# Routed experts in five groups of units, expert numbers packed for TensorE, and a new order of steps

## The chip, the core and the metric

The kernel runs on one NeuronCore of one Trainium2 chip. The metric is the device time of one execution in microseconds (us), as the median of several runs. Five engines work beside each other, each with a queue of its own that it works through in order, and they meet only at semaphores: TensorE (PE; its weight loads are shown as PEld), VectorE (DVE), ScalarE (ACT), GpSimd (POOL) and SyncE (SP). Here SP issues plain DMAs and POOL issues gathers, scatters and adding DMAs.

## The reference

Two layers on 2 x 2048 tokens of width 256, all in float32. The first layer is a gated linear attention with 16 heads and a dense feed-forward block. The second is a gated linear attention with 4 heads and a mixture of experts. The change touches the mixture alone:

```python
logits = x @ router_weight.T                      # 8 experts
scores = sigmoid(logits); choice = scores + correction_bias
# the better of two groups of four experts, then the two best experts in it
topk_idx = top_k(masked, 2); topk_w = scores at topk_idx, divided by their sum
g = x @ w_gate[e]; u = x @ w_up[e]; y = (silu(g) * u) @ w_down[e]     # width 128 inside
out = x_in + sum over the two experts of topk_w * y + shared expert(x)
```

## The kernel before

The 4096 tokens are eight units (u = 0 to 7) of 512. A unit passes through the first layer in the first 586 us of the span, and through the second layer in rounds: round r runs the attention of unit r+1 beside the mixture of unit r. After the attention of unit 7 there is a last stretch, the tail, with only mixture work.

**The mixture of a unit** (letter `b` in the order tables): `ln`, `xn`, `xT` normalise and transpose the unit; `rt` is the router's product and `route` the choice of two experts on DVE; `ps` counts on TensorE where in its expert's list each token stands; `slots` turns that into row numbers; `scat0` to `scat3` scatter the tokens' rows from SBUF to `rows_in` in HBM, sorted by expert (L1321, two indirect DMAs each). `g`, `h`, `D` are the shared expert.

**The routed experts** (letter `k`, in the tail also `K`) work on a pair of units at a time. `tab` (`table_dve`) makes from the counts a table in SBUF: for each block of 128 rows the number of its expert and the row at which it begins. How many blocks each expert needs is only known on the chip, so a pair always runs the most that can occur, 23 blocks, two to a step, 12 steps. A step i has six parts: `L` loads two blocks from `rows_in` (SP, L1356); `X` transposes them (L1371); `G` multiplies by gate and up weights (12 matmuls, since every float32 product is three matmuls of split halves, L305 to L307); `H` transposes the result (L1387); `Y` multiplies by the down weight (6 matmuls); `S` stores two blocks to `rows_out` (SP, L1358). Between them ACT copies or splits what TensorE wrote (`blk_xh` L1411, silu L1112 to L1116, `blk_hh` L1424, the copy of Y into `hfull` L1428) and DVE makes the low halves and the products (`blk_xl` L1438, `blk_s` L1444 and L1446, `blk_hl` L1449).

The place of a block's weights in SBUF depends on its expert. TensorE therefore reads the number into a register ahead of each block in `G` (L1377) and again in `Y` (L1391):

```python
v = pe.value_load(tab[0:1, q % 2, 0, b:b + 1], min_val=0, max_val=(NE - 1) * EXPERT)
... mh[:, bass.ds(v + c, GU)], ml[:, bass.ds(v + c, GU)] ...
```

**The combination** (letter `z`, in the tail also `Z`): POOL gathers for 128 tokens the two result rows each (`zg`, L1477, two indirect DMAs), DVE weights and adds them (`zc`, L1494 and L1496), POOL adds them to the output in HBM by an adding DMA (`za`, L1483). A gather may start when the last stores of its pair have landed. Units 0 to 5 take turns in three row buffers, units 6 and 7 have one each per 128 tokens.

**The attention of the next unit** (letter `a`, steps 2 to 14, `c` its first steps for the unit after): `a2` to `a6` are projections, `a7` to `a12` with `o0` to `o3` the recurrence, `a13` transposes its result (L821, waits for a product `t` of POOL, L1058), `c1` transposes the next unit (L390 on `xn_a`), and `a14` is the output projection (`gh,oh`). Some letters stand for nothing on some engines (`c0` on TensorE and POOL, `a12` on TensorE, `a2` to `a4` and `a11` on POOL).

The order of all this on each engine is written out by hand in the tables `ORDER`: `l1s` for rounds 0 and 1 (no routed experts yet), `l1e` and `l1o` for even and odd rounds (first and second half of a pair's steps), `tail` for the end. In the tail 6 steps of pair 2 and the 12 steps of pair 3 remain, and all eight `z` of pair 2 and eight `Z` of pair 3.

Of the kernel before, what the change touches and what calls it, by code (L numbers as in the profile page):

```python
# [33 lines left out]
def layout(parts):  # L34
    at, out = 0, {}
    for name, cols in parts:
# [8 lines left out]
                      ("w1", KT * F1), ("w2", NF * D)])  # L45
GU, EXPERT = 2 * IE, KT * 2 * IE + D
# [9 lines left out]
                      ("block", 24)])  # L56
# [15 lines left out]

SLOTS = 2 * UT
NBLOCK = (2 * SLOTS + NE * (P - 1)) // P
NSTEP = (NBLOCK + 1) // 2


ROWS = (NE - 1) * SLOTS + (NBLOCK - SLOTS // P) * P


def step_blocks(i):
    return [b for b in (2 * i, 2 * i + 1) if b < NBLOCK]


def step_dmas(q, i):

    same = [j for j in range(NSTEP) if j % 2 == i % 2]
    return q * sum(len(step_blocks(j)) for j in same) + sum(len(step_blocks(j)) for j in same if j <= i)
# [29 lines left out]
def build(nc, x, wm1, wm2, wg, wgk, small, scratch, rows_in, rows_out, out):  # L118
# [5 lines left out]
    with ctx:  # L124
# [74 lines left out]
        tab = sb("tab", [1, 2, 2, 24], i32)  # L199
# [49 lines left out]
        class Use:  # L249
# [3 lines left out]
            def __init__(self, kind, u, name):  # L253
                n, names = RING[kind], USES[kind]
                i = names.index(name)
                before = NU * len(USES["ffn"]) // n if kind == "blk" else 0
                self.n = before + u * (len(names) // n) + i // n
# [806 lines left out]
        def moe_pe(pe, U, s):  # L1064
# [24 lines left out]
            elif s == "ps":  # L1089
# [3 lines left out]
                pe.matmul(use.ps[:, 0:(NT + 1) * NE], col("one", 1).to_broadcast([P, P]), flat(pre[:, u % 2, :, :]),  # L1093
# [51 lines left out]
        ROUTE = (26, 27)  # L1145
        PLACE = (6, 7)

        def route_dve(dve, u):
# [4 lines left out]
            n = [u // 2 * sum(ROUTE) + u % 2 * ROUTE[0]]  # L1153
# [36 lines left out]
            q, r = u // 2, u % 2  # L1190
# [24 lines left out]
            assert n[0] == u // 2 * sum(ROUTE) + (sum(ROUTE) if r else ROUTE[0]), n[0]  # L1215
# [3 lines left out]
        def slots_dve(dve, u):  # L1219

            q, r = u // 2, u % 2
            use = Use("moe", u, "ps")
            use.filled(dve)
            if r:
                dve.tensor_copy(counts, use.ps[0:1, NT * NE:(NT + 1) * NE]).then_inc(S("moe_cnt"), 1)
# [12 lines left out]
        TAB = 9  # L1238

        def table_dve(dve, q):  # L1240
# [16 lines left out]
            if q >= 2:  # L1257
                Use("blk", q - 2, f"Y{NSTEP - 1}").filled(dve)
                for i in range(2):
                    dve.wait_ge(S(f"yst{i}"), 16 * step_dmas(q - 2, NSTEP - 2 + i))  # L1260
# [10 lines left out]
            dve.tensor_scalar(tab[:, q % 2, 0, :], eb, float(EXPERT), None, ALU.mult).then_inc(S("moe_tab"), 1)  # L1271
            dve.scalar_tensor_tensor(out=tab[:, q % 2, 1, :], in0=eb, scalar=float(SLOTS), in1=at_, op0=ALU.mult,
                                     op1=ALU.add).then_inc(S("moe_tab"), 1)
            assert n[0] == (q + 1) * TAB

        def moe_dve(dve, U, s):
# [20 lines left out]
            elif s == "tab" and u % 2:  # L1297
                table_dve(dve, u // 2)
# [7 lines left out]
        def moe_pool(pool, U, s):  # L1306
# [4 lines left out]
            elif s[:-1] == "scat":  # L1311
                j = int(s[-1])
                pool.wait_ge(S("moe_slot"), u + 1)
                if j == 0:
                    pool.wait_ge(S("clear"), 16 * 2 * (NU - 2))
                    if u >= 4:
                        for i in (NSTEP - 2, NSTEP - 1):
                            Use("blk", u // 2 - 2, f"X{i}").filled(pool)
                for k in range(2):
                    index = slot[:, u // 2 % 3, u % 2, k, j:j + 1]  # L1320
# [18 lines left out]
        def blk_sp(sp, U, s):  # L1339
# [554 lines left out]
```

## Time and profile before

| | |
|---|---|
| median of 3 runs | 1223.58 us (1221.12 to 1225.96) |
| the profiled execution's own time | 1225.25 us |
| its span, first to last instruction | 1223.5 us |
| mean granted TensorE clock over the span | 0.888 of full speed |

The page of the profile gives busy times, the span in 40 slices and the chain of waits that ended last. The trace behind it is asked in five ways here: busy time of each engine in given stretches (windows); one line's or one tile's instructions; what an engine waited for; the chain in order of time; and the timeline of an engine. "Issue" as the cause of idle time means that the engine waited for nothing that the profile shows as work: its own sequencer was at register or semaphore instructions.

### The profile page before, as it was taken

The numbers are of one execution on the slowest core, as the hardware profiler recorded it, in microseconds if no ns is written. First come the engines' busy times: TensorE is split into PE (matmuls) and PEld (weight loads), VectorE is DVE, ScalarE is ACT, GpSimd is POOL, SyncE is SP. The second block draws the span as 40 slices with busy tenths as digits, with TensorE's granted clock in tenths as the row PEclk, the third lists the DMA queues.
The fourth block names the chain that finished last, engine by engine and source line by source line (L and its number), as shares of the span: only waits on it lengthen the run. The fifth ranks groups of instructions, "written<-read, shape, count | busy, mean of one in ns | idle before, by whom it ended". The sixth has DMA issues, their size and how long they took to land. (4 is left out here: it accounts for less than half of the span.)

```text
span 1223.5 us, 20702 instructions
## 1 busy us (share of the span) xinstructions
PE 991.8 (81%) x7028; PEld 775.5 (63%) x7028; DVE 764.6 (62%) x1637; ACT 504.3 (41%) x903; POOL 431.3 (35%) x395
## 2 busy tenths in 40 slices
PE   5689999999999999796777789898889898777740
PEld 4366767676757576674666667776677686656530
DVE  4885757575757664645566687676877778742332
ACT  4363535353535353472414154354435453433420
POOL 1224242424151515061242414044652455432226
PEclk9899999999999999797778799798788989976775
DMA  3160706070606000310010122114342143433435
GB/s 139 62 224 2 241 2 232 3 241 2 241 2 232 2 36 2 103 45 21 17 52 18 52 70 95 61 49 138 86 131 57 57 121 87 125 126 111 101 82 99
DMA packets 83396, 109.01 MB, mean 89 GB/s; under 512 B 6880, under 2 KB 71264, under 8 KB 83296
## 3 DMA queue, kind: packets, MB, share of 16 engines
q1 hardware_dynamic: 72544, 86.71, 21.3%
q0 software_dynamic: 10752, 20.98, 7.2%
q8 instruction: 61, 1.00, 0.3%
q14 instruction: 39, 0.32, 0.1%
HBM read 37.41 MB, written 70.25 MB: 88 GB/s over the span
## 5 line engine op out<-in xcount | busy, mean ns | idle before, releaser
L763 POOL TENSOR_TENSOR hl<-hfull,hh 128x512 fp32r<-128x512 f32 x64 | 82.0, 1283 | 89.7 <-ACT hh L735 89.6
L667 DVE TENSOR_TENSOR am<-psA,sm 128x1024 f32<-128x1024 f32 x64 | 76.6, 1217 | 57.5 <-PE psA L532 51.6
L305 PE MATMUL psB<-mh,blk_xh 128*128 x184 | 67.6, 367 | 37.3 <-DVE blk_xl L1438 23.9
L758 POOL TENSOR_TENSOR x<-x,sm 128x1024 f32<-128x1024 f32 x8 | 22.4, 2805 | 212.3 <-DVE xn_b L358 212.3
L688 POOL TENSOR_TENSOR qx<-qp,sm 128x512 f32<-128x512 f32 x64 | 66.2, 1041 | 58.0 <-DVE qp L649 34.0
L305 PEld LDWEIGHTS psB<-mh,blk_xh 128*128 128x128 f32 x184 | 42.8, 232 | 51.4 <-issue 50.7
L305 PE MATMUL psB<-mh,hh 128*128 128x256 f32 x256 | 72.8, 284 | 0.0
L1321 POOL DMA_INDIRECT rows_in<-xn_moe,slot x64 | 63.5, 992 | 22.3 <-issue 17.3
L307 PE MATMUL psB<-mh,hl 128*128 128x256 f32 x256 | 71.2, 278 | 0.0
L306 PE MATMUL psB<-ml,hh 128*128 128x256 f32 x256 | 71.2, 278 | 0.0
L305 PE MATMUL psB<-xh_b,mh 128*128 128x512 f32 x128 | 53.9, 421 | 16.9 <-DVE xl_b L417 16.9
L730 ACT ACTIVATE hfull<-psB,sm 128x512 f32<-128x512 f32 x64 | 43.8, 685 | 57.2 <-PE psB L307 35.6
L1112 ACT ACTIVATE blk_s<-psB 128x256 f32<-128x256 f32 (+1 forms) x48 | 18.0, 374 | 119.4 <-PE psB L307 119.4
L1030 POOL TENSOR_TENSOR vgap<-vgap,sm 128x1024 f32<-128x1024 f32 x8 | 17.1, 2142 | 138.3 <-ACT qx L921 138.3
L532 PE MATMUL psA<-qx,kf 64*128 64x512 f32 x256 | 65.5, 629 | 0.0
L1444 DVE TENSOR_TENSOR blk_s<-blk_s,psB 128x256 f32<-128x256 f32 (+1 forms) x48 | 19.5, 407 | 69.9 <-ACT blk_s L1116 69.9
L307 PE MATMUL psB<-mh,blk_xl 128*128 x184 | 60.8, 331 | 0.0
L306 PE MATMUL psB<-ml,blk_xh 128*128 x184 | 60.8, 331 | 0.0
L305 PEld LDWEIGHTS psB<-mh,hh 128*128 128x128 f32 x256 | 48.0, 187 | 6.7 <-issue 6.7
L1058 POOL TENSOR_TENSOR t<-t,vgap 128x512 f32<-128x512 f32 x16 | 21.2, 1327 | 87.7 <-DVE t L1008 87.7
L307 PE MATMUL psB<-xh_b,ml 128*128 128x512 f32 x128 | 51.5, 402 | 0.0
L306 PE MATMUL psB<-xl_b,mh 128*128 128x512 f32 x128 | 51.2, 400 | 0.0
(322 smaller groups left out, 3227.8 us busy)
## 6 DMA issues: line engine op xcount, KB each, us to landing
rows_in<-zero_rows SPq DMA_DIRECT2D x4, 3072.0 KB, 12.3
rows_out<-zero_rows SPq DMA_DIRECT2D x4, 3072.0 KB, 20.7
blk_x<-rows_in SPq DMA_DIRECT2D x92, 128.0 KB, 2.1
rows_out<-hfull SPq DMA_DIRECT2D x92, 128.0 KB, 1.7
rows_in<-zero_rows SPq DMA_DIRECT2D x2, 2944.0 KB, 11.5
rows_out<-zero_rows SPq DMA_DIRECT2D x2, 2944.0 KB, 19.3
x<-in_x SPq DMA_DIRECT2D x8, 512.0 KB, 4.1
between<-x SPq DMA_DIRECT2D x8, 512.0 KB, 2.7
```

Of the source, the lines that this page charges most:

```text
L305: pe.matmul(psum, wh, xh, start=first, stop=False, skip_group_check=True)
L306: pe.matmul(psum, wh, xl, start=False, stop=False, skip_group_check=True)
L307: return pe.matmul(psum, wl, xh, start=False, stop=last, skip_group_check=True)
L532: last = pe.matmul(use.ps[:, g, :], kf[rows, hf, c * P:(c + 1) * P], qx[rows, c % 2, :], start=True, stop=True)
L667: dve.tensor_tensor(am[:, 2 * (c % 2):2 * (c % 2) + 2, :].rearrange("p g (h t) -> p (g h) t", h=4), use.ps.rearrange("p g (h t) -> p (g h) ...
L688: pool.tensor_tensor(heads(qx[:, c % 2, :]), bc(qp0[:, hf, c * P:(c + 1) * P], 1, [P, 4, P]), bc(col("hm16", 4), 2, [P, 4, P]), ALU.mult). ...
L730: act.activation(hfull[:, j % 2, :], use.ps, ACT.Gelu, bias=col("b1", NF)[:, j:j + 1])\
L758: pool.tensor_tensor(x1[:, p, :, :], x1[:, p, :, :], bc(col("b2", D), 1, [P, NT, D]), ALU.add)\
L763: pool.tensor_tensor(hl[:, j, :], hfull[:, j % 2, :], hh[:, j, :], ALU.subtract)\
L1058: pool.tensor_tensor(o, o, gate1[:, 2 * i:2 * i + 2, :], ALU.mult).then_inc(S("l1_on"), 1)
L1321: pool.indirect_dma_start(rows_in[u // 2 % 2], bass.IndirectOffsetOnAxis(ap=index, axis=0), moe_xn[j], None).then_inc(S("scat"), 16)
L1444: dve.tensor_tensor(to, to, gu[:, :, 0:IE], ALU.mult).then_inc(S("blk_g"), 1)
```

## The change

- **Groups.** Routed experts work on five groups: units (0,1), (2,3), (4,5), then unit 6 and unit 7 alone. A single unit needs at most 15 blocks in 8 steps. In all there are 3 x 23 + 2 x 15 = 99 blocks in 52 steps, where there were 4 x 23 = 92 in 48. The tail now holds 6 steps of pair (4,5) (`k`), 8 of unit 6 (`K`) and 8 of unit 7 (`J`), with combinations `z` (eight), `Z` (four) and `Y` (four).
- **Packed expert numbers.** `table_dve` packs the numbers of eight blocks into one word, three bits each (two DVE instructions more per table). TensorE reads one word for eight blocks and takes a block's number out of it by a shift, a mask and a product on the register.
- **Order.** All of `l1s`, `l1e`, `l1o` and `tail` are written anew. In the table for TensorE these lines show it; the other engines follow suit.

```diff
+GROUPS = [(0, 1), (2, 3), (4, 5), (6,), (7,)]
-NBLOCK = (2 * SLOTS + NE * (P - 1)) // P
-NSTEP = (NBLOCK + 1) // 2
+NBLOCK = [(TOPK * len(us) * UT + NE * (P - 1)) // P for us in GROUPS]
+NSTEP = [(n + 1) // 2 for n in NBLOCK]
...
-            dve.tensor_scalar(tab[:, q % 2, 0, :], eb, float(EXPERT), None, ALU.mult).then_inc(S("moe_tab"), 1)
-            dve.scalar_tensor_tensor(out=tab[:, q % 2, 1, :], in0=eb, scalar=float(SLOTS), in1=at_, op0=ALU.mult,
+            dve.scalar_tensor_tensor(out=tab[:, q % 2, 0:24], in0=eb, scalar=float(SLOTS), in1=at_, op0=ALU.mult,
                                      op1=ALU.add).then_inc(S("moe_tab"), 1)
+            dve.wait_ge(S("moe_tab"), 2 * q + 1)
+            link(dve.tensor_tensor(st, eb, col("octal", 24, 1), ALU.mult))
+            link(dve.tensor_reduce(at_[:, 0:3], st.rearrange("p (a b) -> p a b", b=8), axis=AX.X, op=ALU.add))
+            dve.tensor_copy(tab[:, q % 2, 24:27], at_[:, 0:3]).then_inc(S("moe_tab"), 1)
...
+        def expert(pe, q, b):
+
+            if (q, b // 8) not in experts:
+                experts[q, b // 8] = pe.value_load(tab[0:1, q % 2, 24 + b // 8:25 + b // 8], min_val=0,
+                                                   max_val=8 ** 8 - 1)
+            return (experts[q, b // 8] >> (3 * (b % 8)) & (NE - 1)) * EXPERT
...
-                    v = pe.value_load(tab[0:1, q % 2, 0, b:b + 1], min_val=0, max_val=(NE - 1) * EXPERT)
+                    v = expert(pe, q, b)
...
             "l1s": {
-                "pe": "a2 bxT a3 brt a4 a5 c0 bg a6 a7 a8 bps a9 o0 a10 o1 a11 a12 o2 o3 a13 bD c1 a14",
+                "pe": "a2 c0 bxT a3 a4 brt bg a5 a6 a7 bps a8 a9 o0 a10 o1 a11 o2 o3 a12 bD a13 c1 a14",
...
             "l1e": {
-                "pe": "a2 a3 c0 kX0 a4 a5 bxT kG0 kX1 brt kH0 kG1 kY0 a6 kX2 bg kH1 kG2 a7 a8 kY1 kX3 kH2 a9 kG3 "
-                      "kY2 kX4 a10 o0 o1 bps kH3 kG4 a11 o2 kY3 kX5 kH4 o3 bD kG5 a12 kY4 kX6 a13 kH5 c1 a14",
+                "pe": "kX0 a2 kG0 a3 a4 kX1 a5 bxT kH0 kG1 kY0 kX2 brt a6 kH1 bg a7 kG2 kY1 a8 kX3 kH2 kG3 kY2 a9 "
+                      "o0 kX4 a10 o1 kH3 bps a11 o2 o3 kG4 bD a12 c0 kY3 kX5 kH4 a13 kG5 c1 kY4 kX6 a14 kH5",
...
             "l1o": {
-                "pe": "a2 kG6 kY5 a3 kX7 bxT kH6 a4 kG7 brt kY6 a5 a6 kX8 kH7 bg kG8 a7 kY7 kX9 a8 kH8 a9 bps kG9 "
-                      "a10 o0 kY8 c0 o1 a11 kX10 kH9 bD a12 o2 kG10 o3 kY9 kX11 kH10 a13 kG11 c1 kY10 kH11 a14 "
-                      "kY11",
+                "pe": "kG6 a2 kY5 kX7 a3 bxT kH6 a4 kG7 brt kY6 a5 kX8 kH7 bg a6 kG8 bps kY7 a7 a8 kX9 kH8 a9 kG9 "
+                      "o0 kY8 kX10 a10 o1 kH9 kG10 a11 a12 o2 kY9 bD kX11 o3 kH10 kG11 kY10 a13 kH11 kY11 c0 c1 "
+                      "a14",
```

The other edits (`row_at`, `stored_rows`, `step_dmas`, `Use` and the waits that name a pair) put groups where pairs stood. A load, a store, a gather and a step's products are as before.

**TensorE, one block of G in an even round.** Before, the block begins with a load from the table, a range check and the sum of an address:

```order
L1377 TENSOR_LOAD tab
L1377 ISA x2
L305 ISA
L305 MATMUL psB<-mh,blk_xh 128x256
L306 REGISTER_ALU
L306 MATMUL psB<-ml,blk_xh 128x256
```

Now, in the same round, with line numbers that have grown by 9 (L314 is L305):

```order
L314 REGISTER_ALU x2
L314 ISA
L314 MATMUL psB<-mh,blk_xh 128x256
L315 REGISTER_ALU
L315 MATMUL psB<-ml,blk_xh 128x256
```

The table load and the range check are gone from the block; two register operations stand in their place (and in Y none, only the sum of the address). Over the program TENSOR_LOAD on TensorE falls from 184 to 13.

**TensorE, the end of an even round** (`sm,t` is `a13`, `xn_a` is `c1`, `gh,oh` is `a14`). Before:

```order
L1371 MATMUL psB<-sm,blk_x 128x128 x4
L821 MATMUL psA<-sm,t 128x128 x8
L1387 MATMUL psB<-sm,blk_s 128x128 x2
L390 MATMUL psA<-sm,xn_a 128x128 x8
L305 MATMUL psA<-gh,oh 128x256
```

Now, from `a13` to the first of G5, and from the last of G5 on:

```order
L1408 MATMUL psB<-sm,blk_s 128x128 x2
L830 MATMUL psA<-sm,t 128x128 x8
L314 REGISTER_ALU x2
L314 ISA
L314 MATMUL psB<-mh,blk_xh 128x256
```

```order
L316 MATMUL psB<-mh,blk_xl 128x256
L399 MATMUL psA<-sm,xn_a 128x128 x8
L314 ISA
L314 MATMUL psB<-mh,blk_hh 128x256
```

G5 moved from ahead of `a13` to behind it, and Y4 and X6 from ahead of it to behind `c1`, in front of `a14`. In odd rounds it went the other way: G11 and Y10 stood behind `a13` and now stand ahead of it.

**POOL, the end of the program.** Before, eight combinations (16 gathers) stand behind the last store, and then their adding DMAs:

```order
L1483 DMA out<-ktok 128x256
L1477 DMA am<-rows_out,slot 128x256 x8
L1477 DMA gg<-rows_out,slot 128x256 x2
L1483 DMA out<-xn_b 128x256
L1477 DMA gg<-rows_out,slot 128x256 x2
L1477 DMA kf<-rows_out,slot 128x256 x4
```

Now the four of unit 6 (`am`) come earlier, with their adding DMAs, and the four of unit 7 (`gg`, `kf`) alone are last:

```order
L1503 DMA out<-am 128x256 x3
L1497 DMA gg<-rows_out,slot 128x256 x4
L1497 DMA kf<-rows_out,slot 128x256 x2
L1503 DMA out<-st 128x256
L1497 DMA kf<-rows_out,slot 128x256 x2
L1503 DMA out<-gg 128x256 x2
L1503 DMA out<-kf 128x256 x2
```

Behind the last store stand 8 gathers and 5 adding DMAs where there were 16 and 10.

## Rows read from the trace of the kernel before

**Rows 1.** Windows: stretch, its length, busy us (instructions) by engine, clock, DMA

```profile
586.00:712.00 126.00, 97.26 (x425) 79.31 (x426) 80.90 (x228) 37.90 (x75) 40.72 (x34) 0.78 0.10 35
712.00:1055.00 343.00, 297.35 (x1686) 249.55 (x1685) 257.72 (x666) 158.52 (x344) 149.12 (x132) 0.89 0.31 91
1055.00:1098.00 43.00, 31.24 (x173) 25.67 (x173) 22.84 (x79) 17.63 (x42) 11.04 (x12) 0.85 0.36 104
1098.00:1184.00 86.00, 59.25 (x275) 48.92 (x275) 28.00 (x64) 30.97 (x72) 22.10 (x22) 0.72 0.39 100
1160.00:1177.00 17.00, 9.88 (x58) 7.11 (x58) 7.31 (x18) 7.64 (x18) 6.05 (x6) 1.00 0.40 93
1184.00:1223.50 39.50, 0.23 (x2) 0.00 (x0) 6.97 (x16) 0.39 (x1) 24.73 (x26) 0.50 0.47 93
```

**Rows 2.** Chain in order of time, one step of the tail: start us, us, what

```profile
1121.47 0.57 PE psB L305
...
1126.06 0.42 issue
...
1126.53 0.60 ACT blk_xh L1411
...
1127.16 0.70 DVE blk_xl L1438
1127.86 0.89 issue
1128.75 0.38 PE psB L305
```

**Rows 3.** One line's instructions: sequencer work of L1377, L305, L306 (ns min/median/max)

```profile
L1377 PEldq TENSOR_LOAD <-tab x92: 295/302/618, 713.1 to 1177.0; - x92
L1377 PEldq FUSED_REGOPS  x92: 151/151/165, 713.6 to 1177.4; - x92
...
L305 PEldq FUSED_REGOPS  x276: 46/46/46, 713.9 to 1183.1; - x138
...
L306 PEldq ALU_OP  x276: 32/32/42, 714.1 to 1183.2; - x138
```

**Rows 4.** What TensorE waited for, 712 to 1055: us, times, longest

```profile
PE psB L305 <- issue: 12.4, 34, 0.7
PE psB L305 <- DVE blk_xl L1438: 7.2, 5, 2.2
PE psA L305 <- DVE xl_a L417: 2.9, 2, 1.5
PE psB L1371 <- DMA blk_x<-rows_in: 2.7, 2, 1.5
PE psA L390 <- DVE xn_moe L358: 2.5, 2, 1.3
PE psA L390 <- DVE ol L1015: 2.5, 2, 1.5
```

**Rows 5.** What TensorE waited for, 1055 to 1184

```profile
PE psB L305 <- issue: 12.7, 24, 2.1
PE psB L305 <- DVE blk_hl L1449: 1.6, 1, 1.6
```

**Rows 6.** Timeline of TensorE, tail: start, us, instruction, idle before and its end

```profile
1051.11 0.28 PE L305 MATMUL psB<-mh,blk_xh 128*128 x1
...
1099.78 0.58 PE L305 MATMUL psB<-mh,blk_xh 128*128 x1 [0.43 <-issue]
...
1164.15 0.38 PE L305 MATMUL psB<-mh,blk_xh 128*128 x1 [1.51 <-DVE blk_xl L1438]
...
1171.37 0.38 PE L305 MATMUL psB<-mh,blk_xh 128*128 x1 [2.09 <-issue]
...
1183.82 0.41 PE L307 MATMUL psB<-mh,blk_hl 128*128 x1
```

**Rows 7.** Timeline of POOL, the end

```profile
1187.84 1.05 POOL L1477 DMA_INDIRECT am<-rows_out,slot  x1 [15.60 <-issue]
1189.19 0.98 POOL L1477 DMA_INDIRECT am<-rows_out,slot  x1 [0.30 <-issue]
...
1208.10 0.95 POOL L1477 DMA_INDIRECT kf<-rows_out,slot  x1 [0.31 <-issue]
1209.05 2.81 POOL L1483 DMA_DIRECT2D out<-am  x3
```

**Rows 8.** Timeline of DVE: the last product of the combination

```profile
1211.24 0.48 DVE L1496 SCALAR_TENSOR_TENSOR kf<-kf,wk 128x256 f32<-128x256 f32 x1
```

**Rows 9.** Timeline of DVE: its part of `bD`, in the tail

```profile
1084.96 1.27 DVE L1304 TENSOR_TENSOR x<-x,psA 128x512 f32<-128x512 f32 x2
```

**Rows 10.** What TensorE waited for in round 0, 586 to 647.5

```profile
PE psA L821 <- POOL t L1058: 4.1, 1, 4.1
PE psA L305 <- DVE xl_b L417: 2.5, 1, 2.5
```

More of the change, by code:

```diff
@@ L45 @@
                       ("w1", KT * F1), ("w2", NF * D)])
+TOPK = 2
 GU, EXPERT = 2 * IE, KT * 2 * IE + D
@@ L253, in __init__ @@
             def __init__(self, kind, u, name):
+                if kind == "blk":
+                    i = NU * len(USES["ffn"]) + 4 * sum(NSTEP[:u]) + block_uses(NSTEP[u]).index(name)
+                    self.n, self.ps = i // 3, psB[:, i % 3, :]
+                    self.full, self.free = f"full_B{i % 3}", f"free_B{i % 3}"
+                    return
                 n, names = RING[kind], USES[kind]
                 i = names.index(name)
-                before = NU * len(USES["ffn"]) // n if kind == "blk" else 0
-                self.n = before + u * (len(names) // n) + i // n
+                self.n = u * (len(names) // n) + i // n
                 ahead = [x for x in names if x[0] == "x" and names.index(x) % n == i % n]
@@ L1152, in route_dve @@
             scf = flat(sc[:, :, :])
-            n = [u // 2 * sum(ROUTE) + u % 2 * ROUTE[0]]
+            n = [sum(ROUTE + PLACE[v] for v in range(u))]
             def mark(ins):
@@ L1214, in route_dve @@
             dve.tensor_tensor(w, w, bc(dn[:, 0, :], 1, [P, 2, NT]), ALU.mult).then_inc(S("moe_wk"), 1)
-            assert n[0] == u // 2 * sum(ROUTE) + (sum(ROUTE) if r else ROUTE[0]), n[0]
+            assert n[0] == sum(ROUTE + PLACE[v] for v in range(u + 1))
         counts = t1[0:1, 1, 488:496]
         def slots_dve(dve, u):
-            q, r = u // 2, u % 2
+            q, r = GROUP[u], PLACE[u]
             use = Use("moe", u, "ps")
             use.filled(dve)
-            if r:
+            if u == GROUPS[q][-1]:
                 dve.tensor_copy(counts, use.ps[0:1, NT * NE:(NT + 1) * NE]).then_inc(S("moe_cnt"), 1)
@@ L1257, in table_dve @@
             if q >= 2:
-                Use("blk", q - 2, f"Y{NSTEP - 1}").filled(dve)
-                for i in range(2):
-                    dve.wait_ge(S(f"yst{i}"), 16 * step_dmas(q - 2, NSTEP - 2 + i))
+                Use("blk", q - 2, f"Y{NSTEP[q - 2] - 1}").filled(dve)
+                for i in (NSTEP[q - 2] - 2, NSTEP[q - 2] - 1):
+                    stored_rows(dve, q - 2, i)
             link(dve.tensor_tensor(over, bc(counts, 2, [1, NE, NE]), bc(col("rows", NE, 1), 1, [1, NE, NE]), ALU.is_gt))
@@ L1604, in rounds @@
                 edge(b, "stored", unit(NU - 2))
-            def pair(q):
-                return (q,) if 0 <= q < NU // 2 else None
             def sparse_rounds(name):
                 edge("l1", "rounds", None)
-                for r in range(NU - 1):
-                    more = {"k": ("blk", pair(r // 2 - 1)), "z": ("comb", pair(r // 2 - 2) if r % 2 == 0 else None)}
-                    run(beside(name, "l1", unit(r + 1), "moe", unit(r), unit(r + 2) if r + 2 < NU else None,
-                               "l1s" if r < 2 else "l1o" if r % 2 else "l1e", more))
-                q = NU // 2 - 1
-                more = {"k": ("blk", pair(q - 1)), "z": ("comb", pair(q - 1)), "K": ("blk", pair(q)),
-                        "Z": ("comb", pair(q))}
-                run(beside(name, "l1", None, "moe", unit(NU - 1), None, "tail", more))
+                for r, (table, work) in enumerate(ROUNDS):
+                    more = {c: (kind, None if q is None else (q,)) for c, (kind, q) in work.items()}
+                    run(beside(name, "l1", unit(r + 1) if r + 1 < NU else None, "moe", unit(r),
+                               unit(r + 2) if r + 2 < NU else None, table, more))
             edge("l0", "start", None)
```

119 lines of the change are left out of this document (63 added, 56 removed), and 76 rows, old and new, of the table ORDER.

## The prediction

> **What bounds the kernel now.** I read the windows first [rows 1]. In rounds 2 to 6 (712 to 1055 us) TensorE is busy 297.35 of 343 us, and no other engine comes near. So it is the bound there, and what can be won is its idle 45.6 us, or its clock (0.89). In rounds 0 and 1 (586 to 712) it idles 29 us, on the attention's chain of steps. From 1055 on nothing is full: TensorE 59 of 86 us, DVE 28, ACT 31. That stretch is a loop of waits, one turn per step, and the chain in order of time shows a turn [rows 2]: from G at 1121.47 to the next G at 1128.75, products until 1126.06, then 0.42 us until ACT may take the transposes, 0.60 for the high half, 0.70 for the low half, and 0.89 "issue" before G's first matmul. After 1184 TensorE is done; POOL's gathers and adding DMAs make the last 39.5 us.
>
> What the "issue" is, the sequencer's instructions tell [rows 3]: a load from the table (302 ns), two checks (151 ns and less) and the sum of an address (46 ns), with the start of each between. It stands behind G's wait, since the first of them carries that wait, and ahead of every block of G and Y. In rounds 2 to 6 TensorE lost 12.4 us in 34 places to it [rows 4], from 1055 to 1184 12.7 us in 24 [rows 5], besides the 0.89 inside waits that are booked on `blk_xl`.
>
> **The packed numbers.** Two register operations of 32 ns and the address's 46 ns stand where load, checks and sum stood. Of the 0.89 us, 0.52 are the four instructions' own time, so starting them costs some 0.37, or 0.07 each; with two short ones in place of the load and the checks I get 0.45, a gain of 0.44 us per wait. The trace shows no block without a load. One bound is that nothing is gained, the other that all 0.89 go; 0.44 lies between, nearest to the instructions' own times.
>
> *Tail.* The twelve steps of pair 3 took from 1099.78 to 1184.2 [rows 6], 7.04 us each. The gain per step is 0.44 at G, and 0.4 from the gaps within G and Y (12.7 us over 18 steps are 0.7, of which I leave 0.3 for issue that is counted with the 0.44). So a step takes 6.2 us. It is not under 5.9, where the conversions alone would leave it, and not over 7.04.
>
> *Rounds 2 to 6.* 12.4 us of issue and 0.44 behind each of the five waits on `blk_xl`: 14.6 us. TensorE's other 33 us of waits stand on attention and conversions, and a gain just ahead of such a wait is lost in it. I take two thirds, -9.7; the bounds are 0 and -14.6.
>
> On this a rule bears. The trace shows a load ahead of a block with TensorE idle behind it, 34 times in rounds 2 to 6 [rows 4]. The Trainium skill ("Advanced Engine Details and Errata", Sequencer Loop) says that other engine instructions can be read and queued while a control instruction runs. By it the loads would be hidden behind queued matmuls and this term would be 0. The trace disagrees for matmuls whose address comes from the load.
>
> **The groups.** Seven more blocks, four more steps, all in the tail. K and J are 16 steps in place of 12: 16 x 6.2 = 99.2 us, less 1.3 because one more of them has a single block (half of G and Y); against 84.4 that is **+13.5**. The six steps of `k` ahead of them ran from 1051.11 to 1099.78 [rows 6], 8.1 us each, with unit 7's mixture between; 0.84 less each, and its count and down products now stand among K's steps, where waits cover them: **-6**. The wait for unit 7's routing and scatter is no danger: J needs them, and eight steps of K, some 50 us, stand ahead.
>
> At the end eight gathers go [rows 7]. Sixteen and one adding DMA took from 1187.84 to 1209.05; half of them take 10 us less. Behind the last gather, 10 adding DMAs become 5. The last of them waits for DVE's last product, which ended at 1211.72 [rows 8], 2.7 us behind the last gather. Of the 14.4 us from 1209.05 to the end I take 4 off; the bounds are 0 and -6. The end: **-14**. The tail in all: 13.5 - 6 - 14 = **-6.5**, and by the bounds of a step (22 steps) between -13 and +12.
>
> **The new order.** In even rounds G5, Y4 and X6 now stand behind `a13`, where TensorE waited for `ol` and `xl_a` (2.5 and 2.9 us in all, [rows 4]): -5.4, their place ahead of `a13` being filled by G4 and Y3. In odd rounds the filling left: G11 and Y10 stand ahead of `a13`, and Y11 now waits there for its own low half. That is one more wait on `xl_a` (1.5) and one on `blk_hl` (1.6, [rows 5]) in each of two rounds: +6.2. X0 leads the even rounds, ahead of `a2`; its rows come from SP behind the last store, 1.5 us late already [rows 4], and X0 now has less ahead of it: +0.7 twice, and attention queued behind it waits too. DVE does `bD` (1.3 us, [rows 9]) behind `a14`, ahead of the norm that `xn_moe` waits for: +1.3 twice. Together +4.8, bounds 0 and +10. What else the new order of the steps gives I can't count from rows.
>
> In rounds 0 and 1 `a4` stands ahead of `brt`, in the wait on `xl_b` (2.5 us), and `bD` ahead of `a13`, in the wait on POOL's `t` (4.1 us, [rows 10], and the same in round 1). At most -7; but DVE now does its part of `bD` before `ol`, and in round 1 the table too. I take **-4**; the other bound is 0. Scatters that moved ahead of POOL's product `t` fall into its idle time there.
>
> DVE's two more instructions per table cost nothing where 58 of 86 us are idle [rows 1]; in round 1 they are in the bound just given. SP's and POOL's further loads, stores, gathers lie beside the steps, as they do now.
>
> **The sum**, against the execution's own 1225.25 us: rounds 2 to 6 -9.7 + 4.8, rounds 0 and 1 -4, tail -6.5: -15.4, so 1209.9. The median of the runs lies 1.7 lower: 1208. I say **1207**, since what the order gives beside the waits that I priced is left out.
>
> **Rivals.**
> - *The loads are hidden in the rounds.* For it: 33 of 45.6 us of TensorE's waits there are not theirs. Then the first term is 0, and the order costs 4.8. 1223.6 + 4.8 - 4 - 6.5 is **1218**. Against it: TensorE is busy 87% there, and its issue gaps stand alone in 34 places.
> - *The step keeps its pace, and the tail is longer.* After the load goes, a step may be held by ACT, whose queue takes Y's copy ahead of X's split, and by TensorE at half clock. For it: between 1160 and 1177 the clock was at 2.4 GHz [rows 1], and a step took 7.2 us there (1164.15 to 1171.37, [rows 6]), no less than the mean of 7.04. With 7.04 us a step the tail is +12 in place of -6.5; the same cause leaves the rounds without gain, at +4.8 - 4: **1236**. It decides from 6.5 us a step on: there 22 steps eat what the end gives back. Against it: the 0.89 is on the chain in rows, in series with ACT and DVE.
> - *Full gain and a faster clock.* The clock was 0.72 from 1098 to 1184 and 0.89 in the rounds [rows 1], with TensorE's idle between the two. If fewer gaps keep it at 2.4 GHz, a step takes 5.9 us (tail -13), the rounds give all 14.6 with no price for the order, and rounds 0 and 1 give 7: **1190**. The Trainium skill ("TensorE: Matmul & The Clock Gate", The HAM clock gate) says that the half clock is the default and activity releases it; by that rule the gain feeds itself. The trace agrees in direction only: the emptier stretches have the lower clock.
> - That the change doesn't do what it says is out: the built program has 13 table loads on TensorE where 184 were.
>
> **How the numbers follow.** Chances: the forecast (1200 to 1215) 0.55, hidden loads 0.15, kept pace 0.1, full gain 0.2. The range takes in most of the first, second and fourth: **1190 to 1220**. A measurement of this kernel tells about 0.5% (6 us) from no change. Faster by more than that: the forecast, the full gain and a part of the hidden loads, 0.79; within it 0.13; slower 0.08.
>
> **What would show it.** In the trace of the changed kernel: issue between `blk_xl` and G's first matmul near 0.45 us, and issue ahead of G and Y in the rounds under 3 us; steps of K and J 6.2 us apart; first gather behind the last Y and the end some 21 to 22 us apart, not 35.7; waits on `ol` and `xl_a` gone in even rounds and grown in odd ones; `blk_x` waited for at the head of rounds 4 and 6, 2 us each. Wrong would be steps still 7 us apart with another wait in place of the load, or rounds of the same length with TensorE's idle time moved to attention.

## The result and the profile after

The changed kernel takes 1189.55 us (median of 4 runs, 1188.82 to 1192.48) where the kernel before takes 1222.42 (1221.12 to 1225.96). The ratio is 0.9724, 95% interval 0.9695 to 0.9754: 2.8% faster. The prediction said 1207, and its range ended at 1190.

The profiled execution of the changed kernel took 1189.98 us, its span is 1188.2. Windows of it, with the columns of [rows 1] (stretch, length, busy us and instructions of PE, PEld, DVE, ACT, POOL, granted clock, DMA share, GB/s): rounds 0 and 1, rounds 2 to 6, the steps of K and J in the tail, and the end.

```profile
574.50:699.00 124.50, 90.19 (x405) 69.49 (x405) 80.34 (x220) 35.64 (x70) 40.40 (x34) 0.80 0.09 34
699.00:1031.00 332.00, 282.80 (x1694) 240.84 (x1694) 269.69 (x685) 161.13 (x350) 145.22 (x128) 0.90 0.31 92
...
1071.50:1163.50 92.00, 63.14 (x372) 54.91 (x372) 42.42 (x109) 39.92 (x95) 42.24 (x44) 0.84 0.55 148
1163.50:1188.20 24.70, 0.03 (x1) 0.00 (x0) 3.59 (x8) 0.38 (x1) 12.80 (x13) 0.53 0.41 81
```

The same rounds 2 to 6 before, cut at the same place of a round (the first product `gh,oh` of `a14`):

```profile
699.00:1048.00 349.00, 303.28 (x1696) 254.25 (x1696) 260.57 (x670) 162.25 (x351) 145.54 (x129) 0.89 0.31 91
```

The rounds are 17 us shorter, but TensorE's idle time there grew, from 45.7 to 49.2 us. What shrank by 20.5 us is its *busy* time, with the same products to do. Counted in both traces from each product's start to its shown end or the next start, 15.7 us of the fall lie in the 516 products of G and Y and 4.4 in the other 1180; for those 4.4 the clock, which rose from 0.89 to 0.90, is the likely reason, not a shown one. My sum had looked for the gain in the idle time. The tail, against [rows 6, 7]: K and J take 5.75 us a step (92 us for 16), where pair 3 took 7.04.

A step of K in the changed kernel, from the chain in order of time (start us, us, what), to set beside [rows 2]:

```profile
1101.14 0.60 ACT blk_xh L1432
1101.77 0.70 DVE blk_xl L1459
1102.47 0.44 issue
1102.91 0.38 PE psB L314
...
1107.64 0.44 issue
1108.08 0.38 PE psB L314
```

The issue behind the low half is 0.44 us, where it was 0.89 and 0.45 was forecast. But this step takes 5.2 us, and I had held that none could be under 5.9.

What TensorE waits for in rounds 2 to 6 now (us, times, longest), to set beside [rows 4]:

```profile
PE psB L1408 <- DVE blk_s L1467: 13.5, 7, 3.8
PE psB L314 <- DVE blk_hl L1470: 7.5, 4, 2.4
PE psA L822 <- DVE am L1007: 6.4, 7, 1.6
PE accA L856 <- DVE t L1017: 6.3, 5, 1.5
PE psA L314 <- DVE xl_a L426: 4.6, 5, 1.4
PE psB L314 <- issue: 4.6, 7, 3.2
```

At the end POOL's first gather starts 3.6 us behind TensorE's last product, and from there to the end of the span it is 21.05 us, where it was 35.7 [rows 7]:

```profile
1167.15 1.06 POOL L1497 DMA_INDIRECT gg<-rows_out,slot  x1 [10.74 <-issue]
...
1177.20 1.19 POOL L1497 DMA_INDIRECT kf<-rows_out,slot  x1 [0.30 <-issue]
```

### The profile page after: what moved, and what is told of

Its sections match the earlier page's. It is cut to its first block, busy times and chain, and to the rows that moved or that the text cites. A ratio compares the mean times of both kernels' runs of the same rounds, so it can differ in the third digit from the quotient of the medians.

```text
span 1188.2 us, 20765 instructions
## 1 busy us (share of the span) xinstructions
PE 972.9 (82%) x7112; PEld 765.1 (64%) x7112; DVE 768.8 (65%) x1674; ACT 511.6 (43%) x927; POOL 431.2 (36%) x395
## 3 DMA queue, kind: packets, MB, share of 16 engines
q1 hardware_dynamic: 74560, 88.56, 22.1%
## 4 chain that ended last, share of the span: by engine, by line
PE 59%; DVE 24%; issue 7%; ACT 7%; POOL 2%; DMA 1%; SPq 0%; POOLq 0%; DVEq 0%; ACTq 0%
PE psB L314 9%; PE psB L315 8%; PE psB L316 7%; PE psA L314 6%; PE psA L315 5%; PE psA L316 5%; PE psA L541 5%; PE accA L560 3%; DVE t L633 2%; PE psA L399 2%; PE accA L565 2%; DVE blk_xl L1459 1%; DVE xn_a L367 1%; DVE gg L1031 1%; DVE st L999 1%
## 5 line engine op out<-in xcount | busy, mean ns | idle before, releaser
L314 PE MATMUL psB<-mh,blk_xh 128*128 x198 | 67.4, 340 | 23.4 <-DVE blk_xl L1459 14.2
L314 PE MATMUL psB<-mh,hh 128*128 128x256 f32 x256 | 73.5, 287 | 0.0
L314 PE MATMUL psB<-xh_b,mh 128*128 128x512 f32 x128 | 57.0, 445 | 17.2 <-DVE xl_b L426 17.2
L314 PEld LDWEIGHTS psB<-mh,blk_xh 128*128 128x128 f32 x198 | 42.9, 217 | 33.1 <-issue 32.9
L315 PE MATMUL psB<-ml,blk_xh 128*128 x198 | 61.9, 313 | 0.0
L316 PE MATMUL psB<-mh,blk_xl 128*128 x198 | 61.7, 311 | 0.0
L315 PE MATMUL psB<-xl_b,mh 128*128 128x512 f32 x128 | 55.0, 430 | 0.0
L316 PE MATMUL psB<-xh_b,ml 128*128 128x512 f32 x128 | 54.3, 425 | 0.0
L613 ACT ACTIVATE oh<-accA 128x512 fp32r<-128x512 f32 x16 | 9.4, 590 | 102.7 <-PE accA L565 102.7
L314 PEld LDWEIGHTS psB<-mh,hh 128*128 128x128 f32 x256 | 48.1, 188 | 6.7 <-issue 6.7
## 6 DMA issues: line engine op xcount, KB each, us to landing
rows_in<-zero_rows SPq DMA_DIRECT2D x4, 3072.0 KB, 12.7
```

What stands on the lines that cost most here:

```text
L314: pe.matmul(psum, wh, xh, start=first, stop=False, skip_group_check=True)
L315: pe.matmul(psum, wh, xl, start=False, stop=False, skip_group_check=True)
L316: return pe.matmul(psum, wl, xh, start=False, stop=last, skip_group_check=True)
```

## The experiments

All kernels in one table, each against runs of the kernel before on the same chip. All are edits of the changed kernel; where one is called the kernel before with something, groups, tables and tail are put back to the old ones in it. The kernel before had medians of 1222.2 to 1225.2 us on the chips used, so the ratios compare better than the medians. Stages are from the profiled execution, cut at `a14` as above; `k` is the part of the tail ahead of the first G of K, and "K" holds J where there is one. Stages are steady to some 4 us only: hoist and x_ahead have the same rounds 2 to 6, with 328.1 and 331.6.

| kernel | median us | ratio to before, 95% interval | rounds 0, 1 | 2 to 6 | k | K | end |
|---|---|---|---|---|---|---|---|
| before | 1222.4 | | 122.9 | 349.2 | 51.5 | 84.4 | 39.3 |
| changed | 1189.6 | 0.9695 to 0.9754 | 124.5 | 332.1 | 40.5 | 92.0 | 24.7 |
| loads_back | 1236.3 | 1.0072 to 1.0143 | 128.2 | 348.2 | 48.3 | 111.7 | 24.5 |
| old_order | 1185.7 | 0.9670 to 0.9725 | 122.7 | 325.3 | 42.7 | 91.7 | 24.4 |
| old_tail | 1184.3 | 0.9641 to 0.9701 | 128.7 | 330.1 | 44.9 | 68.0 | 39.7 |
| packed_alone | 1181.4 | 0.9626 to 0.9680 | 123.8 | 327.1 | 47.8 | 67.0 | 39.6 |
| loads_early | 1175.2 | 0.9569 to 0.9644 | 121.9 | 328.2 | 47.1 | 62.9 | 39.1 |
| hoist | 1176.3 | 0.9586 to 0.9654 | 121.9 | 328.1 | 46.3 | 63.4 | 39.2 |
| load_in_g_only | 1207.2 | 0.9834 to 0.9907 | 121.8 | 336.7 | 52.2 | 80.8 | 39.8 |
| filler | 1180.4 | 0.9618 to 0.9687 | 122.7 | 327.2 | 48.4 | 65.4 | 39.3 |
| loads_filler | 1221.6 | 0.9941 to 1.0006 | 124.0 | 346.9 | 56.0 | 80.9 | 40.2 |
| old_rounds_0_1 | 1194.0 | 0.9737 to 0.9784 | 122.5 | 338.2 | 39.4 | 91.5 | 24.7 |
| old_odd_rounds | 1195.5 | 0.9732 to 0.9792 | 124.3 | 335.4 | 40.5 | 93.9 | 24.9 |
| x_ahead | 1177.5 | 0.9578 to 0.9643 | 122.0 | 331.6 | 47.7 | 61.9 | 39.3 |
| x_ahead_even_new | 1183.9 | 0.9649 to 0.9712 | 122.9 | 336.3 | 47.5 | 62.2 | 39.3 |
| x_ahead_2 | 1174.3 | 0.9545 to 0.9663 | 120.5 | 327.2 | 48.4 | 61.1 | 39.9 |

**The three parts apart.** Theory A is the prediction's sum; rival B has the gain come from the order and the groups, with the loads hidden.

*loads_back* takes the packing out of the changed kernel:

```diff
-            return (experts[q, b // 8] >> (3 * (b % 8)) & (NE - 1)) * EXPERT
+            return pe.value_load(tab[0:1, q % 2, 24 + b:25 + b], min_val=0, max_val=(NE - 1) * EXPERT)
```

> The changed kernel with one part undone: TensorE loads each block's expert number from the table again, in G and in Y; groups and order stay as changed. Theory A (the prediction's: the loads stand on TensorE's path in the rounds and in every step of the tail): rounds 2 to 6 lose the 9.7 us of its sum, the 22 steps of the tail 0.84 us each, 18.5, so 1189.5 + 28 = about 1217 us. Rival B (order and groups carry the rounds' part, the loads are hidden there behind queued products): only the tail's steps lose, 0.44 to 0.84 us each, so 1199 to 1208 us, with rounds 2 to 6 as long as in the changed kernel, 332 us.

*old_order* has the three old tables of the rounds:

```diff
-                "pe": "a2 c0 bxT a3 a4 brt bg a5 a6 a7 bps a8 a9 o0 a10 o1 a11 o2 o3 a12 bD a13 c1 a14",
+                "pe": "a2 bxT a3 brt a4 a5 c0 bg a6 a7 a8 bps a9 o0 a10 o1 a11 a12 o2 o3 a13 bD c1 a14",
...
-                "pe": "kX0 a2 kG0 a3 a4 kX1 a5 bxT kH0 kG1 kY0 kX2 brt a6 kH1 bg a7 kG2 kY1 a8 kX3 kH2 kG3 kY2 a9 "
+                "pe": "a2 a3 c0 kX0 a4 a5 bxT kG0 kX1 brt kH0 kG1 kY0 a6 kX2 bg kH1 kG2 a7 a8 kY1 kX3 kH2 a9 kG3 "
...
```

> The changed kernel with the old order in all seven rounds; packed numbers, groups and new tail stay. The table of unit 6, which the old order doesn't have, is put where the new order has it on DVE, behind H4 of round 6. Theory A (the sum: the new order costs 4.8 us in rounds 2 to 6 and gives 4 in rounds 0 and 1): about 1189 us, no change that can be told. Rival B (the new order gave what the prediction missed in rounds 2 to 6): 12 us slower, about 1201 us, with the loss in rounds 2 to 6.

*old_tail* has four pairs and the old table of the tail:

```diff
-GROUPS = [(0, 1), (2, 3), (4, 5), (6,), (7,)]
+GROUPS = [(0, 1), (2, 3), (4, 5), (6, 7)]
```

> The changed kernel with four pairs and the old tail (12 steps of pair 3, sixteen gathers at the end); packed numbers and the new order of rounds stay. Theory A (the sum's groups: four steps more cost some 23 us, eight gathers fewer give back 14): faster, about 1180 us. Rival B (the single unit 6 also lets its steps start before unit 7 is routed, some 10 us earlier than pair 3 could): about 1190 us, no change; and if steps are shorter in the new tail for a reason of their own, slower, up to 1200 us.

*packed_alone* has both: old tables of the rounds, four pairs, old tail. What is left of the change is the packing.

> The kernel before with packed numbers alone: four pairs, old tail, old order. Theory A: rounds 2 to 6 gain 9.7 us and the 18 steps of the tail 0.84 us each, 15 us, so 1222.4 - 25 = about 1198 us. Rival B (loads hidden in the rounds): 8 to 15 us in the tail alone, 1207 to 1214 us, rounds 2 to 6 as long as before, 349 us.

The packing alone takes 41 us off (1222.4 to 1181.4), more than the whole change. Without it the rest is slower than before, by 14 us (1236.3). So both theories fall: B because its rounds would have stayed at 332 us and are 348.2 again; A because it put 25 to 28 us on the loads, and they cost 41 in the old order and 47 in the new with its groups. Against packed_alone the new order costs 3 us (old_tail), the groups 4 (old_order); against the changed kernel 4 and 5. The two intervals overlap in each of these four pairs, so none of the four is shown by itself. The cost of order and groups together is shown: packed_alone (0.9626 to 0.9680) lies clear of the changed kernel (0.9695 to 0.9754). The windows of packed_alone (rounds 2 to 6, K) show the gain in the rounds, in *busy* time, and in the steps:

```profile
698.40:1025.50 327.10, 284.83 (x1697) 241.13 (x1697) 271.12 (x675) 161.37 (x351) 144.46 (x128) 0.91 0.33 97
...
1073.30:1140.30 67.00, 45.84 (x272) 39.57 (x272) 28.04 (x63) 30.68 (x71) 22.53 (x22) 0.84 0.51 137
```

**Why a load costs more than its "issue" row.** The timeline of TensorE before, one step of K in the stretch where the clock was 1.00: the seams between the two blocks of G, between G and Y, and between the blocks of Y (start, us, instruction, idle before it and its end).

```profile
1164.84 0.28 PE L307 MATMUL psB<-mh,blk_xl 128*128 x1
1165.52 0.39 PE L305 MATMUL psB<-mh,blk_xh 128*128 x1 [0.40 <-issue]
...
1166.22 0.28 PE L307 MATMUL psB<-mh,blk_xl 128*128 x1
1166.80 0.38 PE L305 MATMUL psB<-mh,blk_hh 128*128 x1 [0.30 <-issue]
...
1167.14 0.28 PE L307 MATMUL psB<-mh,blk_hl 128*128 x1
1167.69 0.38 PE L305 MATMUL psB<-mh,blk_hh 128*128 x1 [0.27 <-issue]
...
1168.03 0.29 PE L307 MATMUL psB<-mh,blk_hl 128*128 x1
```

And packed_alone, at full clock too:

```profile
1108.47 0.38 PE L314 MATMUL psB<-mh,blk_xh 128*128 x1 [0.69 <-DVE blk_xl L1459]
...
1109.16 0.28 PE L316 MATMUL psB<-mh,blk_xl 128*128 x1
1109.27 0.28 PE L314 MATMUL psB<-mh,blk_xh 128*128 x1
...
1110.18 0.28 PE L316 MATMUL psB<-mh,blk_hl 128*128 x1
1110.29 0.28 PE L314 MATMUL psB<-mh,blk_hh 128*128 x1
...
1110.52 0.28 PE L316 MATMUL psB<-mh,blk_hl 128*128 x1
...
1113.59 0.38 PE L314 MATMUL psB<-mh,blk_xh 128*128 x1 [0.69 <-DVE blk_xl L1459]
```

Read the starts, not the idle in brackets. Products follow each other every 0.11 us, while a row shows 0.28 us each, since their ends are modelled and overlap the next. At the seam from 1166.22 to 1166.80 the next product is 0.58 us behind the last, 0.47 more than without a load; the row owns to 0.30. The rest stands in "busy". The first product behind a pause (shown as 0.38) costs 0.1 us more. From first to last start, G and Y of one step take 3.88 us before (1164.15 [rows 6] to 1168.03) and 2.05 in packed_alone: 1.83 us for three loads, where the three rows show 0.97 idle. The fourth load, behind G's wait, costs 0.45 more (0.89 against 0.44).

At half clock the same seams cost little. First and last product of G and Y in a step before, and in a step of the changed kernel, which has no such loads; the granted clock was 0.50 throughout both:

```profile
1121.47 0.57 PE L305 MATMUL psB<-mh,blk_xh 128*128 x1 [1.82 <-DVE blk_xl L1438]
...
1125.62 0.39 PE L307 MATMUL psB<-mh,blk_hl 128*128 x1
```

```profile
1077.87 0.58 PE L314 MATMUL psB<-mh,blk_xh 128*128 x1 [0.34 <-issue]
...
1081.65 0.41 PE L316 MATMUL psB<-mh,blk_hl 128*128 x1
```

That is 4.15 us with loads (3.85 in the step from 1106.42) and 3.78 without, where full clock had 3.88 and 2.05. Products at half clock follow each other every 0.21 us, and the loads lie beside them. So with loads the full clock gives G and Y 0.3 us at most, and without them 1.7; each of the two gains needs the other.

**Place or number of the loads.** *loads_early* needs no packing: the number is loaded once per block, behind X, and kept in a register for G and Y.

```diff
+            if s[0] == "X":
+                if i == 0:
+                    pe.wait_ge(S("moe_tab"), 2 * (q + 1))
+                for b in blocks:
+                    held[q, b] = pe.snap(expert(pe, q, b))
...
-                    v = expert(pe, q, b)
+                    v = held[q, b]
```

> The kernel before, four pairs and old order, no packing: each block's number is loaded from the table once, behind the step's X, and kept in a register for G and Y. 92 loads where there were 184, none of them behind a wait or between the blocks of G and Y. Theory C (a load costs by its place: behind G's wait it adds to the chain, between blocks it breaks the stream of products): all of packed_alone's gain comes back, and the two register operations leave G's wait too, 1174 to 1184 us. Rival D (a load costs TensorE its own time wherever it stands): half of the loads, half of the gain of 41, about 1202 us.

At 1175.2 us theory C came true. 92 loads of the same length (median 300 ns) cost nothing that can be told from none (hoist, 1176.3). The two loads of one step of its tail, and the seam of Y and X beside them:

```profile
L1373 PEldq TENSOR_LOAD <-tab x2: 297/416/536, 1094.0 to 1095.0; - x2
```

```profile
1094.54 0.28 PE L316 MATMUL psB<-mh,blk_hl 128*128 x1
1094.65 0.60 PE L1388 MATMUL psB<-sm,blk_x 128*128 128x128 f32 x4
```

The first load starts during Y, and the products of Y and X, which stand ahead of it in the queue, go on without a gap; behind X, H waits for DVE until 1096.49 in any case. In the rounds, where attention products often stand behind X, no wait on issue ahead of G or Y is left either. Before, a load began ahead of its seam too: the one for G's second block at 1164.5, while products of the first block started until 1164.84. But from there to the first product of its own block (1165.52) it is 1.0 us, of which the products ahead cover 0.4. The Trainium skill ("Advanced Engine Details and Errata", Sequencer Loop) says that other engine instructions can be read and queued while a control instruction runs. These traces agree in that queued products go on beside a load; loads_back shows that this doesn't hide a load whose own block stands next.

*hoist* is packed_alone with the number put into a register behind X (the lines of loads_early, with a `reg_mov` of the packed expression).

> packed_alone with the block's number worked out into a register behind the step's X, so that behind G's wait only the sum of the address is left (0.24 us where 0.44 stand, as Y's wait shows in the changed kernel). If the step is a chain in which this stands in series: 0.2 us in each of 18 steps of the tail and up to 0.2 in some of the 28 of the rounds, 1174 to 1178 us. If another engine holds the step: no change, 1181 us.

The 0.44 us behind the low half are 0.24 now, in hoist's chain:

```profile
1122.62 0.70 DVE blk_xl L1468
1123.32 0.24 issue
1123.56 0.38 PE psB L314
```

Steps at full clock take 4.92 us, 0.2 less, and the median is 5 us lower (the intervals overlap). By the steps, what stands on the chain is worth what the chain shows.

*load_in_g_only*: Y uses the register that G has loaded.

```diff
-                    v = expert(pe, q, b)
+                    v = held[q, b]
```

> The kernel before, but Y uses the register that G has loaded: loads in G alone, 92 of 184. By the gaps between the last product of one block and the first of the next (before: second block of G 0.18 us over the normal distance in the rounds, of Y 0.27, G to Y 0.26) Y's loads cost as much as G's: 20 of the 41 us come off, about 1202 us. Rival (Y's loads are hidden behind G's queued products, and only the load behind G's wait counts): under 8 us come off, 1214 to 1222 us.

At 1207.2 us, Y's loads are worth 15 of the 41 us, a little less than half. In the rounds they gave 12.5 us, but in the tail 2.9 (steps of K 6.9 us, window below, clock 0.74): TensorE fell to half clock within each G, and Y went at half clock too, where a load costs little.

```profile
1084.75:1160.30 75.55, 53.40 (x256) 45.91 (x257) 25.92 (x58) 28.98 (x65) 21.99 (x22) 0.74 0.42 107
```

**Load or clock.** *filler* and *loads_filler* give TensorE six products more per step of K, ahead of H, in packed_alone and in the kernel before.

```diff
+            if q == 3 and s[0] == "H" and i:
+                for _ in range(6):
+                    pe.matmul(accA[:, 0:256], mh[:, 0:P], mh[:, 0:256], start=True, stop=True, skip_group_check=True)
```

> packed_alone with six more products per step of K in the tail, constants into a bank that is free there, behind X and ahead of H, where TensorE waits 0.8 to 1.2 us; their results are not used. In packed_alone the steps of K fall in two kinds, 5.1 to 5.2 us at full clock and 6.2 to 6.7 with a stretch at half clock, 5.6 in the mean. Theory E (the work that TensorE is given sets its clock there): the granted clock of K rises to 1.00, all steps take 5.2 us, 5 us faster, about 1176 us. Rival F (the clock follows something else): steps as long as before or, where the products are in the way at half clock (six take 1.3 us), 0.3 longer, 1181 to 1185 us.

> The kernel before with the filler's six products per step of K in the tail; table loads in G and Y stay. Theory G (at full clock four loads cost a step some 2 us of their own, as in the kernel before, where the clock was 1.00 from 1160 to 1177 and steps took 7.2 us against 5.1 without loads): the clock of K rises over 0.9, and steps still take 6.9 to 7.2 us, so 1218 to 1224 us. Theory H (most of it is the clock that the loads' gaps bring down): with the clock up, steps take 5.6 to 6.2 us, 10 to 17 us faster, 1205 to 1212 us.

Both clocks rose: over K from 0.84 to 0.92 in filler, and from 0.72 [rows 1] to 0.96 in loads_filler, where it was 1.00 from 1112 on. Yet a step took 6.9 us there (G starts at 1115.24 and, nine steps on, at 1176.98):

```profile
1112.10:1182.00 69.90, 45.62 (x302) 37.23 (x301) 25.70 (x59) 27.61 (x63) 16.60 (x17) 1.00 0.40 100
```

So at full clock the four loads cost a step some 1.8 us of their own (6.9 against 5.1 in packed_alone's two starts above; seams and wait added up to 2.3, and what covers the difference is open), and theory H falls: the kernel as a whole did not get faster (0.9941 to 1.0006). In the kernel before, at 0.72, the step was 7.0. The half-clock steps above show why the two are so close: the loads then lie beside products that last longer, so that either cause alone brings little. In filler the clock was 1.00 from 1102 on, and the last six steps took 5.2 us in the mean; in packed_alone, with 0.95 there, 5.3. Theory E is right on the clock, but its 5 us did not come: the ratios to the kernel before are 0.9652 and 0.9653.

The Trainium skill ("TensorE: Matmul & The Clock Gate", The HAM clock gate) says that half clock is the default and activity releases it. These two runs agree: added products alone took the clock of K from 0.72 to 0.96. It doesn't follow that time comes back.

**The new order, by rounds.** *old_rounds_0_1* and *old_odd_rounds* put one old table each into the changed kernel (POOL's line of the first):

```diff
-                "pool": "a2 a3 a4 c0 a5 a6 a7 a8 a9 c1 bh a10 bscat0 a11 bscat1 a12 bscat2 a13 a14 bscat3",
+                "pool": "a2 a3 a4 a5 a6 c0 a7 a8 bh a9 a10 a11 a12 bscat0 bscat1 a13 c1 bscat2 a14 bscat3",
...
```

> The changed kernel with the old order in rounds 0 and 1 alone. By the prediction's sum the new order gives 4 us there, so this would be 1193 us with rounds 0 and 1 at 128 us. By the stages of the other runs (rounds 0 and 1 took 121.8 to 123.8 us in seven kernels with the old order, 124.4 to 128.6 in three with the new) it costs 1 to 5 us: 1185 to 1188 us, rounds 0 and 1 near 122.5.

> The changed kernel with the old order in the odd rounds (3 and 5) alone. The prediction's sum puts 6.2 us on their new order (G11 and Y10 ahead of the attention's last transpose, and one wait more on each of xl_a and blk_hl): 1183 us, with rounds 3 and 5 at 65 each in place of 68.0 and 66.8. By old_order's stages they would be 62.5 each: 9.6 us less, 1180 us. If the even rounds' new order, which leads into them, is what costs, no change: 1189 us.

Both are slower than the changed kernel, by 4 and 6 us (by the ratios some 4.5 each, with intervals that overlap). old_rounds_0_1 lands where the sum said, but not by its way: rounds 0 and 1 took 122.5 us, not 128, and round 2 is 7.2 longer. old_odd_rounds goes against all three readings: rounds 3 and 5 did become shorter (64.2 and 61.7 us for 68.0 and 66.8), but rounds 4 and 6 took 72.5 and 72.9 for 67.5 and 65.6. The waits of TensorE in the round that follows name the cause (round 2 of old_rounds_0_1, then round 4 of old_odd_rounds, where round 6 has 5.6 us more); the changed kernel has no such wait:

```profile
PE psB L1392 <- DMA blk_x<-rows_in: 5.7, 1, 5.7
```

```profile
PE psB L1392 <- DMA blk_x<-rows_in: 5.8, 1, 5.8
```

The last scatter ahead of round 2, on POOL's timeline of old_rounds_0_1 and of the changed kernel:

```profile
697.86 0.96 POOL L1333 DMA_INDIRECT rows_in<-xn_moe,slot  x1 [0.30 <-issue]
```

```profile
694.20 0.96 POOL L1333 DMA_INDIRECT rows_in<-xn_moe,slot  x1 [0.30 <-issue]
```

The new tables scatter 3.7 us earlier, and the new even round needs that, since it begins with X0. The tables are one package: with an old one ahead of it, X0 at the head stands 5.7 us in the attention's way.

**Shorter steps.** In hoist, *x_ahead* moves X of K one step ahead (below, on TensorE), *x_ahead_2* also the combinations of pair 2 on DVE, *x_ahead_even_new* the new table of the even rounds.

```diff
-... KG0 KX1 KH0 KG1 KY0 KX2 KH1 KG2 KY1 KX3 ...
+... KX1 KG0 KX2 KH0 KG1 KY0 KX3 KH1 KG2 KY1 KX4 ...
```

> hoist with the transposes X of the steps of K in the tail one step earlier: X of step i+3 behind Y of step i, where X of step i+2 stands, on TensorE, ScalarE and VectorE. Its split is then done a whole step before its G, so G follows H at once; what is left in a step is G 1.6 us, the wait for silu and product 2.4, H 0.3. If G's wait for the low half is on the chain as the trace has it: steps of K 4.3 to 4.5 us at full clock in place of 5.0, 6 to 8 us faster than hoist, 1168 to 1170 us. If ScalarE's queue holds the step (2.6 us of work in it) or the clock falls: steps as before, 1176 us.

> x_ahead with the eight combinations of pair 2 moved on DVE to where their gathers land: the first three right behind each other near the start of K, the others behind H4, H5, H6, H8 and H9. If the waits of DVE for gathers held the last steps: G10 to G11 4.3 us as the others, TensorE done some 5 us earlier, 1170 to 1173 us, under hoist's 1176. If something else holds them: as x_ahead, 1177 us.

> x_ahead with the changed kernel's new order in the even rounds 2, 4 and 6 and the old order in rounds 0, 1, 3 and 5. By the prediction's sum the even rounds' new order gives 5.4 us less 0.7 and 1.3 in two of them: about 2 us faster than x_ahead. By the stages of the changed kernel against old_order (64.2, 67.5, 65.6 us against 62.9, 69.2, 68.0) 2.8 us faster. If what an even round gains is lost in the next odd one: no change against x_ahead.

Steps of K fell to 4.25 us, as forecast (starts of G on TensorE's timeline of x_ahead), and the tail didn't get shorter, because DVE's queue has a combination whose gather is late ahead of the last steps:

```profile
1101.22 0.38 PE L317 MATMUL psB<-mh,blk_xh 128*128 x1
...
1105.47 0.38 PE L317 MATMUL psB<-mh,blk_xh 128*128 x1
```

```profile
1127.58 0.35 DVE L1525 TENSOR_SCALAR xn_b<-xn_b,wk 128x256 f32<-128x256 f32 x1 [3.29 <-DMA xn_b<-rows_out,slot]
```

x_ahead_2 moved that wait but a combination still held the last step (6.9 us), and 1174.3 can't be told from hoist's 1176.3. x_ahead_even_new is 6 us slower than x_ahead, where it was to be 2 to 3 faster, again with `blk_x` waited for at the head of round 4.

The fastest versions, loads_early, hoist and x_ahead_2, lie 3.8 to 4.0% under the kernel before and 1.1 to 1.3% under the changed one, with four pairs and the old tables of the rounds.

## Why the prediction was wrong

By stages, rounds 2 to 6 gave 17.1 us where the sum had 4.9, the tail 18.0 where it had 6.5, and rounds 0 and 1 lost 1.6 where 4 were to be gained. The first two fail at the same step, the price of a load.

- **The packed numbers in rounds 2 to 6** were the term that was mis-sized: -9.7 with bounds 0 and -14.6. The loads cost 16.1 us there in the new order (loads_back against changed), 22.1 in the old (before against packed_alone). The step that failed is "12.4 us of issue and 0.44 behind each of the five waits": I took the idle in the rows for the whole price. A row's idle begins at the modelled end of the product ahead, and about half (0.86 of 1.83 us, in a step of the tail at full clock) lay in "busy". So the bound of 14.6 us, all that the rows show, was no bound, and taking two thirds of it went further off.
- **The packed numbers in the tail**: the issue behind G's wait fell from 0.89 to 0.44 as forecast. The gaps within G and Y, put at 0.4 a step, measure 1.83 at full clock. With "not under 5.9", 6.2 us a step became 5.75, and K and J 92 us where 97.9 was forecast; `k` fell by 11.0 us, not 6. The clock of K, which the sum left as it was, rose from 0.72 to 0.84, and without loads that counts: G and Y of a step take 2.05 us at full clock and 3.78 at half.
- **The rival "full gain and a faster clock"** named 1190 (from 1223.6, where the others start, its terms give 1189) and came nearest. That the sum fits is partly luck: it had rounds 0 and 1 at -7, and they lost 1.6, while rounds 2 to 6 and the tail gave more than its -14.6 and -13. Its reason holds for loads and clock together: loads_filler shows that with the loads in place full clock gives nothing. **"Loads hidden"** is out by loads_back. **"The step keeps its pace"** did not come true. Its 1236 is the time of groups and order without the packing (loads_back, 1236.3), by luck in the parts: +9.3 us in the tail and +4.3 in the rounds, where it had +12 and +0.8.
- **The groups**: 16 steps for 12, -14 at the end. The end measured -14.6, the first gather to the end 21.05 as forecast; in sum the groups cost 4 to 5 us, not clear of the noise. The prediction didn't price them apart from the packing.
- **The new order in rounds 2 to 6**: +4.8, bounds 0 and +10; the pairs of runs give +3.0 (old_tail against packed_alone) and +6.8 (changed against old_order), near the spread of a stage. Of its parts, the waits on `ol` within these rounds are gone and those on `blk_hl` grew (7.5 us in 4 places), as forecast; those on `xl_a` stayed (4.4 us before in the same stretch, 4.6 now), so that half of the -5.4 did not come; the 2 us each on `blk_x` did not come, since the scatters moved ahead as well, and the waits on the attention's `am` and `t` (12.7 us) were not seen.
- **Rounds 0 and 1**: -4 forecast, 124.5 us against 122.9 measured. The four kernels with the new table there took 124.3 to 128.7, the others 120.5 to 124.0. The wait on `xl_b` fell as said (5.1 to 2.3), that on `t` fell less (8.3 to 6.8), and DVE's order brought others, in the waits of TensorE there:

```profile
PE psA L399 <- DVE ol L1024: 4.9, 2, 3.5
PE psA L1102 <- DVE qp L1301: 4.5, 2, 2.3
```

The count (`ps`), which stands further ahead now, waits for DVE, and `c1` for `ol`, ahead of which DVE now does `bD` and in round 1 the table. That the same tables save 5.7 us in round 2 I had not seen.

## What to carry to other kernels

Price a break in a stream of products by the distance of the starts on both sides of it, against the normal distance, and not by the idle that the row shows; look for it in busy time as well. A register load behind a wait or between short products cost most of its time here (0.45 and 0.44 to 0.57 us). Beside longer products it cost little, and in a place with products queued ahead of it and a wait behind it nothing, so move it before you pack it. A faster clock and a shorter stream can need each other: test the two together and apart. Separate the parts of a change before you credit any: here one of three gave more than the whole.

## What was not expected of the hardware

- One register load ahead of a block (302 ns by [rows 3], with its checks) put 0.44 to 0.57 us more between two products at full clock, and three of them in a step 0.1 to 0.4 in all at half clock.
- TensorE's clock follows the products it is given, useful or not (0.72 to 0.96 in K by six more a step), and in load_in_g_only it fell in the same place of every step, within G.
- The wait of TensorE in round 3 of the changed kernel, 3.2 us booked as issue, is for the most part a wait for DVE, whose routing stood ahead of the low half of G8:

```profile
786.83 2.40 DVE L1213 TENSOR_TENSOR pre<-pre,mt 128x8 f32<-128x8 f32 x1
...
789.26 0.17 DVE L1213 TENSOR_TENSOR pre<-pre,mt 128x8 f32<-128x8 f32 x1
...
790.06 0.68 DVE L1459 TENSOR_TENSOR blk_xl<-psB,blk_xh 128x512 fp32r<-128x512 f32 x1
```

  The low half is done at 790.74. TensorE then loads the next packed word, at 790.9, and G8's first product starts at 791.76. Why an instruction of 0.17 us took 2.40 is open.
